# Picking the first tile's rows of eight small tables by one-hot matmuls, in a DLRM tower on Trainium2

## The diff under test

The rows of the first tile for the eight tables of 1000 rows no longer come by indirect DMA. The eight tables are loaded whole (1.05 MB, 8 rows to a partition, in one table after another), and the ids of those fields for the first tile are loaded into all 128 partitions (0.52 MB). Both loads stand in the sync engine's queue right behind the ids and ahead of the weights. VectorE compares the ids with the row numbers of each partition (16 comparisons of four fields each, in four buffers), ahead of its work on the weights; TensorE multiplies the resulting 0/1 matrices with the table rows (64 matmuls of 128x128 with 128x32, eight summed for each field), ahead of its first transposes; ScalarE copies the eight results into the tile's rows behind its work on the weights. GpSimd issues 24 lookups for the first tile. Whoever reads the first tile also waits for the eight copies. The table rows and the 0/1 matrices lie in `run`, which is unused until then.

```diff
+SHORT = [1, 6, 12, 14, 20, 21, 23, 25]
+SHORT_ROWS, ROW_TURNS = 1000, 8
+PICK_AT_ONCE = 4
+PICK_BUFS = 4
+PICKS = len(SHORT) // PICK_AT_ONCE * ROW_TURNS
+LONG = [f for f in range(FIELDS) if f not in SHORT]
...
+def rows_landed(tile):
+    return (tile // 2 * FIELDS + (FIELDS if tile % 2 else len(LONG))) * 16
...
+        short_ids_sb = sb("short_ids_sb", [P, len(SHORT), P], mybir.dt.int32)
+        row_of = sb("row_of", [P, ROW_TURNS])
...
+        flat_run = run[:, :, :, :, :].rearrange("p a c j n -> p (a c j n)")
+        short_rows_sb = flat_run[:, 0:len(SHORT) * ROW_TURNS * DIM].rearrange("p (f r d) -> p f r d", r=ROW_TURNS, d=DIM)
+        picks = [flat_run[:, 2048 + i * PICK_AT_ONCE * P:2048 + (i + 1) * PICK_AT_ONCE * P]
+                 .rearrange("p (f b) -> p f b", b=P) for i in range(PICK_BUFS)]
...
             sp.dma_start(ids_sb[:, :, :], ids.rearrange("(t p) f -> p t f", p=P)).then_inc(ids_in, 16)
+            sp.dma_start(short_ids_sb[:, :, :], bass.AP(short_ids.tensor, short_ids.offset,
+                                                        [[0, P], [BATCH, len(SHORT)], [1, P]])).then_inc(short_in, 16)
+            sp.dma_start(short_rows_sb, short_rows.rearrange("p (f r d) -> p f r d", r=ROW_TURNS, d=DIM))\
+                .then_inc(short_in, 16)
             for part, w0 in enumerate((w0_a, w0_b)):
...
+            pool.iota(row_of[:, :], pattern=[[1, ROW_TURNS]], base=0, channel_multiplier=ROW_TURNS,
+                      allow_small_or_imprecise_dtypes=True).then_inc(row_of_ready, 1)
             pool.wait_ge(ids_in, 16)
-            for field in range(FIELDS):
+            for field in LONG:
                 gather(0, field)
-            pool.wait_ge(gathered[0], FIELDS * 16)
+            pool.wait_ge(gathered[0], rows_landed(0))
+            pool.wait_ge(picked, len(SHORT))
...
+            for half in range(len(SHORT) // PICK_AT_ONCE):     # ScalarE, behind its copies of the weights
+                act.wait_ge(pick_used, (half + 1) * ROW_TURNS)
+                for i in range(PICK_AT_ONCE):
+                    act.activation(emb[:, 0, SHORT[half * PICK_AT_ONCE + i], :],
+                                   picked_ps[i][:, half * DIM:(half + 1) * DIM], ACT.Copy).then_inc(picked, 1)
...
+            dve.wait_ge(short_in, 2 * 16)                      # VectorE, ahead of w0_sum
+            dve.wait_ge(row_of_ready, 1)
+            for n in range(PICKS):
+                half, turn = n // ROW_TURNS, n % ROW_TURNS
+                if n >= PICK_BUFS:
+                    dve.wait_ge(pick_used, n - PICK_BUFS + 1)
+                fields = slice(half * PICK_AT_ONCE, (half + 1) * PICK_AT_ONCE)
+                dve.tensor_scalar(picks[n % PICK_BUFS], short_ids_sb[:, fields, :], row_of[:, turn:turn + 1], None,
+                                  ALU.is_equal).then_inc(pick_made, 1)
...
+            pe.wait_ge(short_in, 2 * 16)                       # TensorE, ahead of everything else
+            for n in range(PICKS):
+                half, turn = n // ROW_TURNS, n % ROW_TURNS
+                pe.wait_ge(pick_made, n + 1)
+                for i in range(PICK_AT_ONCE):
+                    last = pe.matmul(picked_ps[i][:, half * DIM:(half + 1) * DIM], picks[n % PICK_BUFS][:, i, :],
+                                     short_rows_sb[:, half * PICK_AT_ONCE + i, turn, :],
+                                     start=(turn == 0), stop=(turn == ROW_TURNS - 1))
+                last.then_inc(pick_used, 1)
```

More of the change, by code:

```diff
@@ L106, in ready_count, with dlrm_tower @@
     return step * OWNER.count(OWNER[slot]) + OWNER[:slot + 1].count(OWNER[slot])
-def dlrm_tower(nc, ids, dense, tables, w_top1, b_top1, w_top2, b_top2, w_top3, w0_a, w0_b, w1,
+def rows_landed(tile):
+    return (tile // 2 * FIELDS + (FIELDS if tile % 2 else len(LONG))) * 16
+def dlrm_tower(nc, ids, short_ids, short_rows, dense, tables, w_top1, b_top1, w_top2, b_top2, w_top3, w0_a, w0_b, w1,
                x_rows, out):
@@ L181, in dlrm_tower @@
         g_ps = [pb(f"g_ps{i}") for i in range(RING)]
+        picked_ps = g_ps[2:2 + PICK_AT_ONCE]
         left = [g_ps[(len(STREAM) + i) % RING] for i in range(RING)]
@@ L189, in dlrm_tower @@
         ids_in = sem("ids_in")
+        short_in = sem("short_in")
+        row_of_ready = sem("row_of_ready")
+        pick_made = sem("pick_made")
+        pick_used = sem("pick_used")
+        picked = sem("picked")
         w0_in = sem("w0_in")
@@ L404, in copy_xe @@
             def copy_xe(tile):
-                act.wait_ge(gathered[tile % 2], (tile // 2 + 1) * FIELDS * 16)
+                act.wait_ge(gathered[tile % 2], rows_landed(tile))
                 act.wait_ge(xt_made, tile * PER_TILE - 1)
@@ L497, in copy_first @@
                     .then_inc(first_x_a, 1)
-            act.wait_ge(gathered[0], FIELDS * 16)
+            act.wait_ge(gathered[0], rows_landed(0))
+            act.wait_ge(picked, len(SHORT))
             copy_first(0)
@@ L678, in _ @@
             dve.wait_ge(dense_t, 2)
-            dve.wait_ge(gathered[0], FIELDS * 16)
+            dve.wait_ge(gathered[0], rows_landed(0))
+            dve.wait_ge(picked, len(SHORT))
             dve.tensor_copy(emb[:, 1, 0:FIELDS // 2, 0:STEPS], emb[:, 0, 0:FIELDS // 2, 0:STEPS]).then_inc(rows_wrapped, 1)
@@ L902 @@
     dense = dram("dense_ctx", inputs["dense_ctx"])
+    short_ids = dram("short_ids", np.asarray(inputs["ids"])[:, SHORT].T)
+    rows = np.zeros((P * ROW_TURNS, len(SHORT), DIM), np.float32)
+    for i, f in enumerate(SHORT):
+        rows[:SHORT_ROWS, i] = inputs[f"tbl_{f}"]
+    short_rows = dram("short_rows", rows.reshape(P, ROW_TURNS, len(SHORT), DIM).transpose(0, 2, 1, 3).reshape(P, -1))
     tables = [dram(f"tbl_{f}", inputs[f"tbl_{f}"]) for f in range(FIELDS)]
@@ L911 @@
     out = nc.dram_tensor("y", (BATCH, 1), F32, kind="ExternalOutput").ap()
-    dlrm_tower(nc, ids, dense, tables, w_top1, b_top1, w_top2, b_top2, w_top3, w0_a, w0_b, w1,
+    dlrm_tower(nc, ids, short_ids, short_rows, dense, tables, w_top1, b_top1, w_top2, b_top2, w_top3, w0_a, w0_b, w1,
                x_rows, out)
```

## What the kernel has to compute

```python
e = jnp.stack([tbl_0[ids[:, 0]], ..., tbl_31[ids[:, 31]]], axis=1)   # 1024 x 32 x 32
x0 = prev = e
for W in (filter_0, filter_1):              # 1024 -> 128, 4096 -> 128
    z = jnp.einsum('bhd,bmd->bhmd', x0, prev).reshape(b, h * m, d)
    prev = relu(jnp.einsum('bpd,pn->bnd', z, W[0])); outs.append(prev)
z = jnp.sum(jnp.concatenate(outs, axis=1), axis=-1)
h = jnp.concatenate([z, dense_ctx], axis=1)
h = jnp.maximum(h @ W_top1 + b_top1, 0.0)
h = jnp.maximum(h @ W_top2 + b_top2, 0.0)
y = h @ W_top3
```

## The kernel as it stood

| | before |
|---|---|
| time, median of 3 runs | 1741.61 us (1741.27 to 1741.84) |
| time of the profiled execution | 1740.68 us |
| its span | 1738.9 us |
| PE busy | 1686.3 us (97%) |
| DVE busy | 1483.3 us (85%) |
| ACT busy | 1476.0 us (85%) |
| POOL busy | 1386.6 us (80%) |
| DMA, mean over the span | 68 GB/s |
| granted clock of TensorE | full speed in every slice |

### One profiled run, no edit

How to read it: one execution, slowest core, us unless ns; L and a number is a source line. 1 busy time by engine, 2 the same in 40 slices (tenths; PEclk the granted TensorE clock), 3 DMA queues, 4 the chain that set the end, 5 groups by cost and what they waited for, 6 DMA issues and landing times.

```text
span 1738.9 us, 27145 instructions
## 1 busy us (share of the span) xinstructions
PE 1686.3 (97%) x6935; PEld 1290.5 (74%) x6935; DVE 1483.3 (85%) x3968; ACT 1476.0 (85%) x5360; POOL 1386.6 (80%) x1149
## 2 busy tenths in 40 slices
PE   0899999999999999999999999999999999999999
PEld 0677777777777777777777777777777777777776
DVE  2688898898898888888889889888888888888895
ACT  2788888888888888888888898888888888888894
POOL 7788888888888888888888888888888886667650
PEclk9999999999999999999999999999999999999999
DMA  4312122212212212212212221221221221221100
GB/s 109 111 56 82 54 72 82 64 61 82 75 50 82 82 46 79 82 46 79 82 56 68 83 67 57 82 79 45 82 82 45 79 82 46 74 79 57 62 1 1
DMA packets 86806, 117.58 MB, mean 68 GB/s; under 512 B 14660, under 2 KB 36932, under 8 KB 86648
## 3 DMA queue, kind: packets, MB, share of 16 engines
q1 hardware_dynamic: 78456, 111.62, 19.7%
q0 software_dynamic: 8192, 4.21, 1.3%
HBM read 107.52 MB, written 8.26 MB: 67 GB/s over the span
## 4 chain that ended last, share of the span: by engine, by line
PE 92%; DVE 3%; POOL 2%; issue 2%; ACT 1%; DMA 0%; DVEq 0%; ACTq 0%
PE g_ps L754 26%; PE g_ps L755 26%; PE g_ps L753 26%; PE c_ps L738 12%; POOL emb L331 2%; DVE run L566 2%; DVE run L574 1%; PE c_ps L731 1%; ACT scaled L437 1%; PE xt_ps L723 0%; ACT g_ps L446 0%; PE g_ps L838 0%; PE g_ps L792 0%; PE g_ps L794 0%; PE g_ps L793 0%
## 5 line engine op out<-in xcount | busy, mean ns | idle before, releaser
L437 ACT ACTIVATE scaled<-g_ps,emb 128x128 f32<-128x128 f32 x3072 | 889.7, 418 | 39.9 <-PE g_ps L755 38.9
L753 PE MATMUL g_ps<-w_hi,p_hi 128*128 128x512 f32 x2048 | 907.1, 443 | 3.7 <-DVE run L574 2.1
L755 PE MATMUL g_ps<-w_hi,p_lo 128*128 128x512 f32 x2048 | 802.2, 392 | 0.0
L754 PE MATMUL g_ps<-w_lo,p_hi 128*128 128x512 f32 x2048 | 801.5, 391 | 0.0
L446 ACT ACTIVATE g_ps<-g_ps,emb 128x128 f32<-128x128 f32 x2048 | 590.8, 385 | 160.3 <-PE g_ps L755 160.2
L566 DVE SCALAR_TENSOR_TENSOR run<-g_ps,emb,run 128x128 f32<-128x128 f32 x2048 | 575.8, 343 | 57.2 <-PE g_ps L755 22.3
L345 POOL TENSOR_TENSOR scaled<-scaled 128x512 f32<-128x512 f32 x256 | 332.4, 1299 | 224.3 <-ACT scaled L437 208.4
L753 PEld LDWEIGHTS g_ps<-w_hi,p_hi 128*128 128x128 f32 x2048 | 384.7, 188 | 147.5 <-issue 58.7
L754 PEld LDWEIGHTS g_ps<-w_lo,p_hi 128*128 128x128 f32 x2048 | 384.9, 188 | 132.8 <-issue 60.6
L574 DVE TENSOR_TENSOR run<-g_ps,run 128x512 f32<-128x512 f32 x512 | 352.5, 688 | 138.7 <-ACT g_ps L446 118.6
L755 PEld LDWEIGHTS g_ps<-w_hi,p_lo 128*128 128x128 f32 x2048 | 384.3, 188 | 83.1
(11 more groups left out here) (110 smaller groups left out, 419.9 us busy)
## 6 DMA issues: line engine op xcount, KB each, us to landing
z<-x_rows SPq DMA_DIRECT2D x252, 256.0 KB, 4.2
x_here<-x_rows SPq DMA_DIRECT2D x63, 256.0 KB, 2.9
z_far<-x_rows SPq DMA_DIRECT2D x63, 256.0 KB, 4.7
x_rows<-xt SPq DMA_DIRECT2D x126, 64.0 KB
emb<-tbl,ids_sb POOLq DMA_INDIRECT x256, 2.9
z<-W_top SPq DMA_DIRECT2D x2, 512.0 KB
z<-w_a SPq DMA_DIRECT2D x1, 384.0 KB, 4.1
z<-w_b SPq DMA_DIRECT2D x1, 384.0 KB, 4.7
```

Of the source, the lines that this page charges most:

```text
L437: last = act.activation(scaled[:, step % SCALED_BUFS, (at * HPB + j) * N2:(at * HPB + j + 1) * N2], ring(step, slot)[:, j * N2:(j + 1) * N ...
L753: pe.matmul(to, hi, w_hi, start=True, stop=False)
L754: pe.matmul(to, hi, w_lo, start=False, stop=False)
L755: pe.matmul(to, lo, w_hi, start=False, stop=True).then_inc(ready, 1)
```

## A guess before measuring

The prediction took GpSimd's lookups alone to bound the start until 46.35 us. With 24, rows land at 35.9 us and weight splits end at 36.1 us; meeting at 36 to 38 us gives 1732.3 us, range 1730.0 to 1737.0 us.

## On the chip

The kernel needs nearly the same time, 0.34% more.

| | before | after |
|---|---|---|
| time, median of 8 runs | 1741.64 us (1740.20 to 1742.49) | 1747.21 us (1746.77 to 1748.06) |
| ratio after / before | | 1.0034, 95% interval 1.0023 to 1.0045 |
| span of the profiled execution | 1738.9 us | 1745.1 us |
| VectorE's last weight split ends | 29.8 us | 52.3 us |
| VectorE's first copy of the first tile into `run` starts | 46.8 us | 52.4 us |

The account below looks back on a forecast made before the run.

Parts of the forecast that it names:

- eight lookups fewer are worth some 10 us: GpSimd at the start: 24 lookups instead of 32, at 1.31 us each; rows there at 35.9 us, 10.4 us earlier.
- the question is whether the weight work is ready by then: VectorE's weight splits: the longer load queue and the picking move their end from 29.8 to 36.1 us, level with the lookups.
- 0.17 us each, and I take 0.2: TensorE's picking: price per f32 matmul, from 24 in 4.17 us; after 48 of 64, w0_sum starts near 20 us.
- It can start at about 9.5 us: Start of the picking on TensorE, behind its loads: about 9.5 us; 1.57 MB more ahead of the weights, estimated 6.3 us.
- everything behind the start only shift: Kernel behind the lookup stage: it only shifts, so what this stage loses, the kernel loses; 9.3 us less predicted.
- The other side: TensorE's small f32 matmuls at 0.5 us each: w0_sum at 34 us, splits end at 50 us, 1745.3 us; chance of slower 0.03.
- Comparisons stretching the lookups: GpSimd's lookups at the start: VectorE's comparisons may stretch some, as one of 1.78 us shows; no total given.

## Afterwards

### Why the prediction was wrong

It had said 1732.3 us, 9.3 us less than before, with a range of 1730.0 to 1737.0 us. The kernel took 1747.21 us, 5.6 us more. The main cause: the picking, placed in front of VectorE's and ScalarE's work on the weights, held VectorE until 36.8 us. Its loads were there only at 15.05 us, the 48 matmuls that VectorE had to wait for took 20.7 us instead of 9.6, and 15.5 us of weight work followed. So VectorE's last weight split ended at 52.3 us, while GpSimd's 24 lookups were done near 36 us.

- **That eight lookups fewer are worth some 10 us: right.** With nothing but the 24 lookups, and none of the picking, the kernel took 1731.38 us, 10.1 us less than before. The first copies of the tile moved from 46.4 to 36.1 us, and the main loop kept the gain.
- **That the question is whether the weight work is ready by then: right, and also the path.** The prediction took VectorE to be held until 48 of the 64 matmuls are through, and then 16 us of work. The trace shows `w0_sum`, the sum with which VectorE's weight work begins, behind exactly 96 TensorE instructions, 48 matmuls, and then 52.26 - 36.81 = 15.5 us.
- **"0.17 us each, and I take 0.2": the first failed step, the term of the picking's matmuls.** They cost 0.43 us each. The price came from 24 transposes that took 4.17 us together. They are f32 but one TensorE instruction each, 24 in the source and 24 in the trace. An f32 matmul proper is two. The page of the kernel before had that to be seen: `c_ps<-z,w_sum` stands there 512 times, and the source has 64 x 4 = 256 of these matmuls. Nor does the small width help: an instruction takes 0.213 us for 32 columns. Over 48 matmuls this is 20.5 us instead of 9.6, 10.9 us of error. With the picking in fp32r, one instruction a matmul, 64 took 13.8 us, and the kernel 1737.64 us.
- **The clock in that price: overlooked, and partly covered by luck.** The 0.17 us is a mean of two paces: twelve transposes started 0.213 us apart before TensorE's clock rose to 2.4 GHz at 49.8 us, and eleven 0.109 us apart behind it. The whole picking ran at the lower clock, 1.2 GHz, where one such instruction costs 0.213 us. Rounding 0.17 up to 0.2 came near that without knowing it, which is why the count of two instructions explains nearly all of the error. At the higher clock two instructions would be 0.22 us, an estimate from the 0.109 us of the transposes, and the forecast of 9.6 us would nearly have held. No run tried this.
- **"It can start at about 9.5 us": the second failed step, the term of the loads.** The table rows and the ids were both there only at 15.05 us, 5.5 us of error. The extra bytes had been priced at the rate of the weights' loads, 251 GB/s. The load of the ids makes 128 partitions read the same 4 KB, and while it ran the engines moved 56 to 136 GB/s. With a copy of the ids for each partition, same bytes, same pieces, both loads were there at 9.11 us and the kernel took 1741.38 us.
- **The two together are the miss, to about 1 us.** 10.9 + 5.5 = 16.4 us, and the weight split ended 16.2 us later than forecast (52.3 against 36.1). With the picking in fp32r and a copy of the ids for each partition at once the kernel took 1732.22 us, 8.7 us less than the kernel before, where the prediction had put 9.3. The prediction let everything behind the start only shift. That holds to some 1 us: in this run TensorE's clock rose later behind the start of the 24 transposes than with the 24 lookups alone (5.3 against 2.7 us), and they took 5.4 us instead of 4.2.
- **The other side was seen, but priced as unlikely.** At 0.5 us a matmul it had put the time at 1745.3 us, by this very chain, against 1747.21 measured. It kept the loads at 9.5 us in that case, and gave slower 3 in 100, though the price of the one new matmul shape came from a row of another kind of operation.
- **Comparisons stretching the lookups: true, without weight.** Paced by TensorE they stretch a lookup from 0.94 us to 1.05 to 1.19 us. The last lookup started at 33.23 us, and none of this is in the chain.

More buffers for the 0/1 matrices alone would not have saved the change: with sixteen instead of four, VectorE is free of the picking at 20.96 us, but the 64 matmuls end at 42.75 us, and the kernel took 1741.91 us, the time of before.

### What to carry to other kernels

Before pricing a new matmul from an old row, compare its count in the trace with its count in the source, and take a row of the same kind, type and width, at the same clock: a transpose is no price for an f32 matmul. A granted clock of 1.00 at the start of a profile can mean that there is no record yet; the spacing of equal instructions tells. Idle time on an engine ahead of a late wait is not free to fill when that engine has a chain of work behind it; work put in front of the chain moves the chain by its whole latency, loads and partner engines included, here 30 us for 8 us of comparisons. A broadcast load near the head of a queue should be counted by its time, not its bytes, since what stands behind it waits too.

### What the runs showed of the hardware that I had not expected

- **An f32 matmul with 32 columns cost 0.43 us, as two instructions of 0.213 us, at the lower clock.** In fp32r it is one instruction, also of 0.213 us. With 512 columns in this kernel, two f32 instructions of `c_ps<-z,w_sum` start 0.43 us apart, at the higher clock. So the time does not fall in step with the columns: a sixteenth of them takes half the time, at half the clock. The Trainium skill, "FP8 and Floating Point Precision", section "TensorE Precision Notes", says that true FP32 takes four passes through the array. At 512 columns an fp32r instruction of `g_ps<-w_hi,p_hi` takes 0.23 us from start to start and the f32 pair 0.86 us, nearly four times that, so the trace agrees. At 32 columns four passes would be some 0.11 us at the lower clock (an estimate, 0.86 us / 16 x 2), a quarter of what was measured. The Trainium skill, "TensorE: Matmul & The Clock Gate", section "LDWEIGHTS (loading the stationary operand)", gives columns / 1.2 in ns for a weight load. For 128 columns that makes 107 ns, an estimate, and 0.213 us is twice that. The transposes, also with 128 weight columns, start 0.109 us apart at the higher clock, which agrees, and 0.213 us apart at the lower one. That the weight loads set the pace of the picking fits this but was only argued; no run here narrowed its weights.
- **27.5 us of picking did not raise TensorE's clock; a few microseconds of transposes were followed by the rise.** In the kernel after, the 128 instructions of the picking run without a gap from 15.7 us on, and the last still comes 0.213 us behind the one before. The clock record at full speed begins at 56.6 us, 3.7 us after the first of the last 20 transposes starts. In the kernel before it begins 2.8 us after the first of them. What makes the difference was not tested.
- **128 partitions reading the same eight 512-byte pieces is slow.** The 0.5 MB took 10.9 us to land, against 4.1 us from separate addresses. The load stood first behind the ids, and the loads behind it were delayed with it (`w_b` landed 15.1 us after its issue instead of 8.9). Where in the memory system the reads get in each other's way was not tested.
- **VectorE's comparisons hold GpSimd's lookups back.** With sixteen buffers the comparisons run back to back from 14.63 to 20.96 us, and in that stretch the timeline of GpSimd has

```profile
17.91 3.26 POOL L366 DMA_INDIRECT emb<-tbl,ids_sb  x1 [0.30 <-issue]
...
23.04 0.94 POOL L366 DMA_INDIRECT emb<-tbl,ids_sb  x1 [0.30 <-issue]
```

The Trainium skill, "DMA: Bandwidth & Descriptors", section "SWDGE vs HWDGE vs iDMA", says that GpSimd writes the descriptors of its DMAs into SBUF and is locked out by VectorE's two-port modes. The lookup of 3.26 us instead of 0.94 agrees with it; that the comparisons ran in such a mode is not shown by any view.
